# Flags of equal neighbouring targets made once and kept in DRAM, index tables by partition, and another order of the queues in a two-layer graph kernel

## What was changed

The flags are made once, for all 49 groups at a time, with one group to a partition (`all_dst`, 49 x 514): whether an edge has its predecessor's target (as a penalty of 0 or -1e30), whether it is the last of its target, and whether its successor has the same target. ScalarE's queue stores the three to DRAM, and a new piece `f_load_flags` on the SyncE queue loads penalty and last-edge flag of a group, two slots deep. The piece `f_flags` of VectorE goes, and the carry of the maximum moves from it into `f_maxima`; in the edge stage the comparison `b_next` is replaced by a load of the same size. The tables of indices are laid out in DRAM with a partition's entries next to each other, and the three index columns come as one array of that layout, made on the host. Nearly all lists of pieces have another order, and some lags differ.

```diff
-    put_dram = nc.dram_tensor("put_dram", [EG * P, T], I32, kind="Internal").ap()
-    row_dram = nc.dram_tensor("row_dram", [EG * P, 2 * T], F32, kind="Internal").ap()
+    put_dram = nc.dram_tensor("put_dram", [P, EG * T], I32, kind="Internal").ap()
+    row_dram = nc.dram_tensor("row_dram", [P, EG * 2 * T], F32, kind="Internal").ap()
+    pen_dram, last_dram, next_dram = (nc.dram_tensor(n + "_dram", [1, EG * R], F32, kind="Internal").ap()
+                                      for n in ("pen", "last", "next"))
...
 # SyncE
-                for i, index in enumerate((src_col, dst_col, next_col)):
-                    sp.dma_start(all_idx[:, i], index.rearrange("(g p) t -> p g t", p=P)).then_inc(idx_all, 16)
+                sp.dma_start(all_idx, idx_table.rearrange("p (i g t) -> p i g t", i=3, t=T)).then_inc(idx_all, 16)
+                sp.dma_start(all_dst, dst_table).then_inc(dst_all, 16)
...
-                    sp.dma_start(f_dst[:, k], dst_row[:, bass.ds(at_r, R + 2)].partition_broadcast(HEADS)).then_inc(f_loaded[k], 16)
...
+                def f_load_flags(a):
+                    s, at_r = a.slot(2), a.row(sp, R)
+                    if first_of(a):
+                        sp.wait_ge(flags_out, 48)
+                    held(sp, sp_passed, f_args_done, a.done(2))
+                    held(sp, sp_passed, f_rlast_done, a.done(2))
+                    sp.dma_start(f_pen[:, s], pen_dram[:, bass.ds(at_r, R)].partition_broadcast(HEADS)).then_inc(f_flagged[a.slot(U)], 16)
+                    sp.dma_start(f_last[:, s], last_dram[:, bass.ds(at_r, R)].partition_broadcast(HEADS)).then_inc(f_flagged[a.slot(U)], 16)
...
-                walk(sp, GROUPS, [(EACH, 0, d_load), (SPARSE, 5, f_spill_rows), (SPARSE, 12, f_spill_q), (SPARSE, 0, f_load), (EACH, 5, d_store)], (1, 2 * T), ROUND)
+                walk(sp, GROUPS, [(SPARSE, 7, f_load_flags), (EACH, 0, d_load), (EACH, 10, d_store), (SPARSE, 14, f_spill_q),
+                                  (SPARSE, 1, f_load), (SPARSE, 6, f_spill_rows)], (1, 2, 2 * T), ROUND)
...
 # GpSimd
-                walk(pool, GROUPS, [(SPARSE, 3, f_gathers((4, 5, 6, 7))), (EACH, 0, d_products), (EACH, 2, d_base),
-                                    (SPARSE, 2, f_gathers((0, 1, 2, 3))), (EACH, 4, d_sum)], (1, 5), ROUND)
+                walk(pool, GROUPS, [(EACH, 3, d_base), (SPARSE, 3, f_gathers((0, 1, 2, 3))),
+                                    (SPARSE, 4, f_gathers((4, 5, 6, 7))), (EACH, 6, d_sum), (EACH, 0, d_products)], (1, 4), ROUND)
...
 # VectorE
+                dve.wait_ge(dst_all, 16)
+                dve.tensor_tensor(all_same, all_dst[:, 1:R + 1], all_dst[:, 0:R], ALU.is_equal).then_inc(flags_all, 1)
+                dve.tensor_tensor(all_last, all_dst[:, 1:R + 1], all_dst[:, 2:R + 2], ALU.not_equal)
+                dve.tensor_tensor(all_next, all_dst[:, 1:R + 1], all_dst[:, 2:R + 2], ALU.is_equal).then_inc(flags_all, 1)
+                dve.wait_ge(flags_all, 1)
+                dve.tensor_scalar(all_pen, all_same, 1.0, FAR, ALU.subtract, ALU.mult).then_inc(flags_all, 1)
...
-                def f_flags(a):
-
-                    s, k = a.slot(2), a.slot(U)
-                    dve.wait_ge(f_loaded[k], a.landed(0, 5))
-                    after(dve, f_rlast_done, a.done(1))
-                    dve.tensor_tensor(f_same[:], f_dst[:, k, 1:R + 1], f_dst[:, k, 0:R], ALU.is_equal)
-                    dve.tensor_tensor(f_last[:], f_dst[:, k, 1:R + 1], f_dst[:, k, 2:R + 2], ALU.not_equal)\
-                       .then_inc(f_flags_done, 1)
...
-                    dve.wait_ge(f_flags_done, a.done())
-                    dve.tensor_scalar(f_pen[:], f_same[:], 1.0, FAR, ALU.subtract, ALU.mult).then_inc(f_pen_done, 1)
...
-                walk(dve, GROUPS, [(EACH, 0, d_stats), (EACH, 4, d_stats_of_y), (EACH, 4, d_spread_of_y), (EACH, 0, d_clipped),
-                                   (SPARSE, 7, f_maxima), (SPARSE, 9, f_sums), (SPARSE, 8, f_denominators), (EACH, 0, d_stats_of_v),
-                                   (SPARSE, 6, f_products), (EACH, 3, d_sums(0)), (EACH, 0, d_dots), (EACH, 4, d_shift_of_y),
-                                   (EACH, 1, d_gates), (SPARSE, 8, f_divisors), (SPARSE, 3, f_stats), (SPARSE, 6, f_flags),
-                                   (EACH, 1, d_shift), (SPARSE, 4, f_shift), (EACH, 3, d_sums(1))], (1, 5, 2 * T), ROUND)
+                walk(dve, GROUPS, [(EACH, 2, d_shift), (EACH, 4, d_sums(1)), (SPARSE, 5, f_shift), (EACH, 0, d_stats),
+                                   (EACH, 4, d_stats_of_y), (EACH, 4, d_spread_of_y), (SPARSE, 9, f_divisors),
+                                   (EACH, 1, d_dots), (EACH, 0, d_clipped), (EACH, 3, d_sums(0)), (EACH, 0, d_stats_of_v),
+                                   (SPARSE, 9, f_sums), (SPARSE, 4, f_stats), (EACH, 1, d_gates),
+                                   (SPARSE, 8, f_denominators), (SPARSE, 6, f_products), (SPARSE, 7, f_maxima),
+                                   (EACH, 4, d_shift_of_y)], (1, 2, 2 * T), ROUND)
...
 # ScalarE
-                act.dma_start(put_dram.rearrange("(g p) t -> p g t", p=P), all_put).then_inc(tables_out, 16)
-                act.dma_start(row_dram.rearrange("(g p) (a t) -> p g a t", p=P, a=2), all_rows).then_inc(tables_out, 16)
+                act.wait_ge(flags_all, 3)
+                for flag, dram in ((all_pen, pen_dram), (all_last, last_dram), (all_next, next_dram)):
+                    act.dma_start(dram.rearrange("a (g r) -> (a g) r", r=R), flag).then_inc(flags_out, 16)
+                act.dma_start(put_dram.rearrange("p (g t) -> p g t", t=T), all_put).then_inc(tables_out, 16)
+                act.dma_start(row_dram.rearrange("p (g a t) -> p g a t", a=2, t=T), all_rows).then_inc(tables_out, 16)
...
 # edge stage, SyncE
-                    sp.dma_start(b_dst[:, k], dst_row[:, bass.ds(at_r + 1, R + 1)].partition_broadcast(P)).then_inc(b_loaded[k], 16)
+                    sp.dma_start(b_next[:, k], next_dram[:, bass.ds(at_r, R)].partition_broadcast(P)).then_inc(b_loaded[k], 16)
...
 # edge stage, VectorE
-                    dve.tensor_tensor(b_next[:], b_dst[:, k, 0:R], b_dst[:, k, 1:R + 1], ALU.is_equal).then_inc(b_next_done, 1)
...
-                    dve.wait_ge(b_next_done, a.done())
...
 # edge stage, GpSimd
-                walk(pool, EG, [(EACH, 0, b_products), (EACH, 11, b_store(2)), (EACH, 11, b_store(3)), (SOLO, 11, b_add(2)),
-                                (SOLO, 11, b_add(3)), (EACH, 10, b_store(0)), (EACH, 10, b_store(1)), (SOLO, 10, b_add(0)),
-                                (SOLO, 10, b_add(1))], (1, 5, T), ROUND, DEEP)
+                walk(pool, EG, [(EACH, 0, b_products), (EACH, 8, b_store(2)), (EACH, 8, b_store(3)), (SOLO, 8, b_add(2)),
+                                (SOLO, 8, b_add(3)), (EACH, 7, b_store(0)), (EACH, 7, b_store(1)), (SOLO, 7, b_add(0)),
+                                (SOLO, 7, b_add(1))], (1, 5, T), ROUND, DEEP)
```

More of the change, by code:

```diff
@@ L124, in held, with build @@
         eng.wait_ge(sem, value)
-def build(nc, x, x_pairs, attrT, fT, w_col, w_row, src_col, dst_col, next_col, src_row, dst_row,
+def build(nc, x, x_pairs, attrT, fT, w_col, w_row, src_col, dst_col, idx_table, src_row, dst_table,
           Wk, Wq, Wv, W_dis, W_beta, ln1_g, ln1_b, W_ff1, W_ff2,
@@ L293, in build @@
             "c_centred")
-        idx_all, put_all, tables_out = sems("idx_all", "put_all", "tables_out")
+        idx_all, put_all, tables_out, dst_all, flags_all, flags_out = sems(
+            "idx_all", "put_all", "tables_out", "dst_all", "flags_all", "flags_out")
         def row(v):
@@ L338, in build @@
         f_idx = fsb("f_idx", [P, U, 2, T], I32)
-        f_dst = fsb("f_dst", [HEADS, U, R + 2], I32)
+        f_pen = fsb("f_pen", [HEADS, 2, R])
+        f_last = fsb("f_last", [HEADS, 2, R])
         f_w = fsb("f_w", [1, U, R])
@@ L377, in build @@
         f_nmr_done = sem("f_nmr_done")
-        f_loaded, f_got, f_xd_out, f_q_out = (ring(n) for n in ("f_loaded", "f_got", "f_xd_out", "f_q_out"))
-        (f_xn_done, f_tr_done, f_h_done, f_kqv_done, f_kv_done, f_flags_done, f_prod_done, f_l_done, f_pen_done,
+        f_loaded, f_flagged, f_got, f_xd_out, f_q_out = (ring(n) for n in ("f_loaded", "f_flagged", "f_got", "f_xd_out", "f_q_out"))
+        (f_xn_done, f_tr_done, f_h_done, f_kqv_done, f_kv_done, f_prod_done, f_l_done,
          f_carry_done, f_max_done, f_was_done, f_args_done, f_exps_done, f_den_done, f_lden_done, f_rden_done,
          f_rlast_done, f_spread_done, f_ev_done, f_sum_done, f_q_done) = named("f", (
-             "xn_done tr_done h_done kqv_done kv_done flags_done prod_done l_done pen_done carry_done max_done was_done "
+             "xn_done tr_done h_done kqv_done kv_done prod_done l_done carry_done max_done was_done "
              "args_done exps_done den_done lden_done rden_done rlast_done spread_done ev_done sum_done q_done"))
@@ L399, in build @@
         d_xc = fsb("d_xc", [P, U, TD * D])
+        out_at = taken[0]
```

(79 more changed lines are left out.)

18 lines of the change are left out of this document (4 added, 14 removed).

## The program it belongs to

```python
# layer 0 (x = relu(layernorm(x)) on entry)
k, q, v = x @ Wk, x @ Wq, edge_attr_128 @ Wv        # 8 heads of 16
logits = (k[src] * q[dst]).sum(-1) / 4 + edge_weight[:, None] @ W_dis
mx  = segment_max(logits, dst)
e   = exp(logits - mx[dst])
att = e / (segment_sum(e, dst)[dst] + 1e-16)
he  = segment_sum(v * att, dst)
beta = sigmoid(concat([he, x, he - x]) @ W_beta)
he  = beta * x + (1 - beta) * he
h   = layernorm(he) * ln1_g + ln1_b
out = layernorm(relu(h @ W_ff1) @ W_ff2 + he)
# layer 1 (x = relu(layernorm(x)) on entry)
Wij = (ssp(edge_attr_32 @ w_f1 + b_f1) @ w_f2 + b_f2) * edge_weight[:, None]
agg = segment_sum((x @ w_in + b_in)[src] * Wij, dst)
out = ssp(agg @ w_o1 + b_o1) @ w_o2 + b_o2
```

## Baseline

| | |
|---|---|
| time, median of 3 runs (lowest, highest) | 3270.37 us (3265.67, 3272.84) |
| the profiled execution: time, span | 3262.51 us, 3260.8 us |
| busy share TensorE, VectorE, ScalarE, GpSimd | 72%, 73%, 69%, 70% |
| mean granted TensorE clock | 0.779 |
| DMA | 291.37 MB, 89 GB/s over the span |
| DMA packets: all, under 512 B | 260212, 143500 |

### Its profile

One profiled execution on the slowest core, in us unless ns is written; L12 is line 12 of the kernel. 1 busy time (PEld: TensorE's weight loads), 2 busy tenths in 40 slices (PEclk: granted clock), 3 DMA queues, 4 the chain that ended last, 5 costly groups with the idle time before them and its releaser, 6 DMA issues. The chain is left out here.

```text
span 3260.8 us, 46714 instructions
## 1 busy us (share of the span) xinstructions
PE 2333.3 (72%) x9908; PEld 1510.2 (46%) x9908; DVE 2376.6 (73%) x6591; ACT 2264.1 (69%) x5933; POOL 2292.5 (70%) x1538
## 2 busy tenths in 40 slices
PE   1788888888888888888883789989899243433432
PEld 0455554545445454454551577767677222222221
DVE  3899999999999999999996899999997111111111
ACT  1798988988889888888984998889888022222221
POOL 2677767767677676776761278878777778888886
PEclk9999988998989999899996777777777555555555
DMA  9653332333323333333323355555554222333322
GB/s 161 223 190 111 101 112 90 110 99 110 101 89 111 98 105 100 95 111 98 99 80 112 84 95 98 99 98 100 93 84 52 27 30 30 31 31 30 31 30 26
DMA packets 260212, 291.37 MB, mean 89 GB/s; under 512 B 143500, under 2 KB 170083, under 8 KB 259985
## 3 DMA queue, kind: packets, MB, share of 16 engines
q1 hardware_dynamic: 158528, 199.77, 20.5%
q0 software_dynamic: 81536, 62.77, 14.7%
q10 hardware_dynamic: 19920, 26.66, 2.7%
HBM read 154.35 MB, written 136.44 MB: 89 GB/s over the span
## 5 line engine op out<-in xcount | busy, mean ns | idle before, releaser
L478 POOL DMA_INDIRECT room<-in_x_dram,room x392 | 472.9, 1206 | 105.1 <-issue 94.8
L1034 PEld LDWEIGHTS bank<-w_c,room 128*128 128x128 f32 x3136 | 443.0, 225 | 202.2 <-issue 117.8
L1034 PE MATMUL bank<-w_c,room 128*128 128x128 f32 x3136 | 479.4, 316 | 67.4 <-ACT room L927 40.5
L593 POOL TENSOR_TENSOR room<-room 128x1024 f32<-128x1024 f32 x98 | 232.1, 2368 | 253.5 <-ACT room L945 252.5
L945 ACT ACTIVATE room<-room 128x128 f32<-128x128 f32 x784 | 328.8, 491 | 98.2 <-DVE room L812 98.1
L1206 POOL DMA_INDIRECT agg<-room x196 | 324.6, 1656 | 89.9 <-issue 63.6
L1021 PE MATMUL bank<-room,w_c 128*128 128x512 f32 x784 | 385.3, 614 | 0.0
L577 POOL TENSOR_TENSOR room<-room,wb_row 128x1024 f32<-128x1024 f32 x98 | 228.8, 2335 | 197.9 <-DVE room L730 196.9
L1206 POOL DMA_INDIRECT out_dram<-room x196 | 315.8, 1611 | 73.6 <-issue 56.4
L911 ACT ACTIVATE room<-room 128x128 f32<-128x128 f32 x784 | 319.1, 493 | 2.6 <-issue 2.6
L1594 ACT ACTIVATE room<-bank 64x512 f32<-64x512 f32 x49 | 29.0, 591 | 418.8 <-PE bank L1698 418.8
(11 more groups left out here) (210 smaller groups left out, 6347.5 us busy)
## 6 DMA issues: line engine op xcount, KB each, us to landing
room<-in_x_pairs_dram SPq DMA_DIRECT2D x98, 512.0 KB, 4.5
out_dram<-room SPq DMA_DIRECT2D x98, 512.0 KB, 3.0
agg<-zeros ACTq DMA_DIRECT2D x50, 512.0 KB
xd_dram<-room SPq DMA_DIRECT2D x49, 264.0 KB, 2.1
room<-xd_dram SPq DMA_DIRECT2D x49, 264.0 KB
room<-in_dst_row_dram SPq DMA_DIRECT2D x49, 256.5 KB
room<-in_attrT_dram SPq DMA_DIRECT2D x49, 256.0 KB
q_dram<-room SPq DMA_DIRECT2D x49, 256.0 KB, 4.8
```

What stands on the lines that cost most here:

```text
L478: pool.indirect_dma_start(to, None, dram, bass.IndirectOffsetOnAxis(ap=index, axis=0), bounds_check=last_row, oob_is_err=False).then_inc(s ...
L593: pool.tensor_tensor(d_out[:, k], d_out[:, k], d_xc[:, k].rearrange("p (j d) -> p j d", j=TD), ALU.add)\
L1034: last = pe.matmul(tiles(D_O)[:, j], d_rz[:, e * H2 + h, j * P:(j + 1) * P], w2_c[:, h], start=(h == 0), stop=(h == H2 - 1))
```

## A guess before measuring

The prediction took VectorE as the fullest engine of a steady pipeline, with ScalarE and TensorE close behind. Savings of 65 + 17 + 30 = 112 us took 3270 to 3158 us, range 3095 to 3220 us.

## Timing with the edit

New time over old: 1.0021, so close to no change.

The changed kernel takes 3275.82 us (median of 20 runs) against 3268.03 us for the kernel before (20 runs): a ratio of 1.0021, 95% interval 1.0014 to 1.0029. It is slower by a fifth of a per cent, where 3.4% less was forecast.

The account below looks back on a forecast made before the run.

Parts of the forecast that it names:

- The flags that leave VectorE in the node stage: Node stage: three flag instructions per edge group leave VectorE, 87.1 us; three quarters, 65 us, saved as ScalarE is close behind.
- The comparison that leaves the edge stage: Edge stage: VectorE's comparison, 33.5 us, goes; half, 17 us, saved because TensorE and ScalarE are nearly as full.
- The start: Kernel start: a shorter table store on ScalarE's queue and smaller scattered loads ahead of it save 30 us.
- the strongest way to the other side: Node stage: new queue order opens 2 us waits on the fullest engine in 98 ticks, adding 196 us: 3354 us; slower 0.08.

## Looking back

### Why the prediction was wrong

The cause of the measured outcome: the change has two halves. Flags made once and tables by partition make the kernel 78 us faster (3190.45 us, 0.9761 of before, with every queue in its old order), and the new order of the queues takes back about 85 us, 74 of them by the lists of the node stage (with the node lists alone put back the kernel took 0.9794 of before, with the whole change 1.0021). In the node stage the order costs time because VectorE's small instructions with two inputs in SBUF come to lie beside GpSimd's long reads of SBUF and stand still until these end: one subtraction of 8 columns went from 170 to 1149 ns on average. Between the old and the new order VectorE's busy time in the node stage rose from 1494.4 to 1590.9 us for the same work, while its idle time fell from 130.1 to 96.9 us. With GpSimd's addition replaced by fills that read nothing, in the new order, that subtraction fell to 168 ns and the kernel to 3154.53 us in one run; with an addition that lasted as long as those fills but read, it stayed at 985 ns and the kernel took 3239.62 us.

Point by point:

- **The flags that leave VectorE in the node stage, forecast 65 us: the kind was right, the size was not.** 43 us came back with the old order (1667.5 to 1624.5 us). The three instructions did go, but VectorE's busy time in the stage fell by 59.6 us only (1554.0 to 1494.4), and its idle time rose by 16.5 us. One small instruction ran into GpSimd's addition and grew from 33.6 to 70.1 us, another met GpSimd less often and fell from 61.5 to 39.6. What the rest of the 87 us met was not broken down.
- **The comparison that leaves the edge stage, forecast 17 us: nothing.** With the old order the stage took 798.4 us for 797.8. VectorE's mixing step grew there from 55.1 to 87.2 us, about as much as the comparison had cost. The ends of its 19 executions over 450 ns follow GpSimd's product by 154 to 162 ns, so it looks like the same contention, but this is not shown: no run took that product's reads away.
- **The start, forecast 30 us: 27.** ScalarE's first node work came at 28.5 instead of 55.8 us. The table's store held its queue for 0.49 us instead of 15.86, which is 15.4 us of the 27; four stores of zeros behind it gave another 8.2 us, which the forecast did not name.
- **The step that failed: the new order was priced at zero in the sum.** The sum took off what the removed instructions and the start had cost and added nothing for the order. The order was named as the strongest way to the other side, as a wait of 2 us in each of 98 ticks, but held for improbable (0.08 for slower). Measured, the order of the node stage cost 74 us, about 0.75 us per tick, and that of the edge stage about 11 us. It did not come as a wait of VectorE either: it stood in the busy time of other instructions. The sum took their durations as if they belonged to the instruction, and the profile of before already showed otherwise: a step of 8 columns took 627 ns there, others of the same width 170.
- **The edge stage's order** gave 24 us in the gap behind the stage, with stores that lag less, and lost 37 us in the stage, where VectorE now waits for others instead of standing beside GpSimd. Which of its pieces does that was not tried, and the 11 us that remain are hardly clear of noise.

The Trainium skill ("SBUF — State Buffer", "Who interferes with whom") states the contention of two-input VectorE instructions with GpSimd's reads, and the two runs on GpSimd's addition agree with it: 168 ns beside writes, 985 ns beside reads. That section could have named the risk ahead of the change; its size depended on how the two queues meet, which only the runs showed.

What is open: which order would keep the 78 us and avoid the collisions. Moving the stalled subtraction, with the piece that it belongs to and a second small piece, behind 2 us of one-input work made the kernel 6.0% slower than before: the stall moved to three other instructions, ScalarE got its input later, and VectorE's idle time in the node stage grew by 146 us. Nor was the addition replaced by fills in the old order, so how much the old order would gain without these collisions is not known.

### What to carry to other kernels

Look for instructions of one shape with very different means: a tiny VectorE step that takes several times as long as its twins may be standing still beside GpSimd, and then its busy time is really a wait that no list of waits shows. Whether its long executions end just behind a GpSimd instruction tells, as it did here. A change that reorders queues has to be judged apart from what it removes, with one run that keeps the old order; here that run was 2.4% faster than before while the whole change was 0.2% slower. And where VectorE has steps with two inputs in SBUF while GpSimd reads SBUF, the order of both queues has to be planned together, as for a shared buffer: here the same work took VectorE 96.5 us longer in one order than in the other.

### What the runs showed of the hardware

The stalled instruction is reported as busy from its own start, and that start can lie ahead of GpSimd's: in all 34 long executions the subtraction began 0.60 to 0.62 us before the addition's reported start and still ended just after it, while the two-input instruction 0.2 us earlier took 0.16 us. So the reported starts do not tell which of the two will stand still. A gather's issue on GpSimd beside them did no harm: those earlier instructions all ran inside one, and with the fills in place the subtraction, too, ran inside one in 0.17 us.

In the moment shown above the stall of VectorE cost TensorE twice, in waiting and in clock. Around it, the changed kernel's granted clock by stretch (the third value from the end, before the DMA share and the GB/s):

```profile
897.00:901.00 4.00, 0.00 (x0) 0.00 (x0) 3.93 (x6) 0.61 (x2) 3.29 (x2) 0.87 0.63 219
901.00:904.00 3.00, 2.90 (x13) 2.94 (x14) 2.97 (x10) 3.00 (x9) 0.00 (x0) 0.50 0.01 3
904.00:908.00 4.00, 4.00 (x13) 2.68 (x13) 3.93 (x8) 4.00 (x12) 1.13 (x1) 0.65 0.00 0
908.00:912.00 4.00, 4.00 (x22) 2.51 (x20) 3.90 (x17) 3.21 (x7) 3.86 (x3) 1.00 0.00 0
```

TensorE stood idle for over 4 us behind the stalled subtraction and then ran at 0.50, the lower of its two levels (1.2 of 2.4 GHz), before it came back to 1.00. Between 300 and 1500 us the mean granted clock was 0.87 in the changed kernel, 0.88 with the shorter addition that still read, and 0.91 before, with the old order, and with GpSimd's addition replaced by fills. What the lower clock alone cost in time was not measured.
